# Three reorderings, an edge softmax in columns, and centred output weights for the last normalisation

## The diff under test

The tensor order interleaves `base` with `score` and `qv.1` differently, and the filler counts go from 4, 1, 4, 1 to 2, 5, 1 behind the scores. `rstd.2.2` goes ahead of `split3.2` on ScalarE. `qv.0` issues the four products that need only the high part of the gathered x ahead of the two that need the low part. In the softmax, scores and segment maxima are each transposed to columns of edges, and the subtraction and the exponential are done there on 128 x 16 instead of 8 x 256. W_out is made to have zero mean over its output features, so the last layer's sum has the mean of x, which has been normalised; the last normalisation multiplies by the reciprocal deviation alone, and the squares of block 1 are summed on ScalarE instead of by VectorE's statistics.

```diff
 "tensor":
-        qv.0 base.2 base.3 score qv.1 base.0 base.1 awake.8.4 expcol awake.9.1 dens awake.5.4 share.0 share.1
-        awake.10.1 wout.0 wout.1 scatter""",
+        qv.0 base.2 score base.3 qv.1 base.0 erows mcols base.1 awake.8.2 dens awake.5.5 share.0 share.1 awake.10.1
+        wout.0 wout.1 scatter""",
 "scalar":
-        rowsum.3 w_qv weights g.1 picked t2.0 t2.1 std.0 l2.0 t2.2 t2.3 std.1 l2.1 l2.2 l2.3 rstd.2.0 norm.2.0.0
-        split3.0 norm.2.0.1 split3.1 rstd.2.1 split3.2 rstd.2.2 split3.3 gather.0 qv.0 gather.1 qv.1 exp expand
-        wout.0 wout.1 rstd.3.0 front rstd.3.1 norm.3.0 norm.3.1 store""",
+        rowsum.3 w_qv wmean weights g.1 wzero picked t2.0 t2.1 std.0 l2.0 t2.2 t2.3 std.1 l2.1 l2.2 l2.3 rstd.2.0
+        norm.2.0.0 split3.0 norm.2.0.1 split3.1 rstd.2.1 rstd.2.2 split3.2 split3.3 gather.0 qv.0 gather.1 erow ecol
+        exp qv.1 expand wout.0 wout.1 square rstd.3.0 front rstd.3.1 norm.3.0 norm.3.1 store""",
 "vector":
-        chain.2.2 norm.2.1 split3.1 norm.2.2 split3.2 split3.3 gather.0 leaky gather.1 seg expcol shares expand
-        mix.0 mix.1 wout.0 wout.1 stats.3.0 chain.3.0 stats.3.1 shift.3.0 chain.3.1 norm.3.0 shift.3.1 norm.3.1""",
+        chain.2.2 norm.2.1 split3.1 norm.2.2 split3.2 split3.3 gather.0 leaky gather.1 seg diff shares expand mix.0
+        mix.1 wout.0 wout.1 stats.3.0 chain.3.0 stats.3.1 chain.3.1 norm.3.0 norm.3.1""",
...
+        SQUARED_BLOCK = 1
...
         AWAKE = (...
-                 (5, "exp_col", 0), (0, "bt.0", 0), (4, "loop2", NB - 1),
-                 (2, "seg", 0), (5, "seg", 2), (2, "shares_0", 0))
+                 (5, "diff", 0), (0, "bt.0", 0), (4, "loop2", NB - 1),
+                 (2, "seg", 1), (5, "diff", 0), (2, "shares_0", 0))
...
 # ScalarE
+            def square():
+                ac.wait_ge(pe_done, pe["scatter", SQUARED_BLOCK])
+                for b in range(GB):
+                    ins = A.activation(compared[:, block_of(1 + b)], normed(3, SQUARED_BLOCK, b), ACT.Square,
+                                       scale=D ** -0.5, accum_out=moments[:, SQUARED_BLOCK * GB + b, 1:2])
+                ins.then_inc(act_done, 1)
+
+            def wmean():
+                arrived(ac, "l3")
+                copy(compared[:, 0:D], w_out, scale=-1.0 / D, accum_out=out_mean).then_inc(act_done, 1)
+
+            def wzero():
+                ac.wait_ge(act_done, act["w_out_mean", 0])
+                A.activation(w_out, w_out, ACT.Identity, bias=out_mean, scale=1.0).then_inc(act_done, 1)
+
+            def last_norm(a, b):
+                c = a * GB + b
+                return copy(X[:, a, b, :], normed(3, a, b), scale=rstds[:, c:c + 1])
...
             def front():
-                ac.wait_ge(dve_done, dve["shift.3.0", 0])
-                A.activation(X[:, 0, 0, :], normed(3, 0, 0), ACT.Identity, bias=shift[:, 0:1], scale=rstds[:, 0:1])
+                ac.wait_ge(dve_done, dve["moments.3.0", 0])
+                ac.wait_ge(act_done, act["rstd.3.0", 0])
+                last_norm(0, 0)
...
+            def erow():
+                ac.wait_ge(pe_done, pe["score", 0])
+                ac.wait_ge(dve_done, dve["seg", 0])
+                copy(seg[:, 2, :], ps[0:HR, 3, 0:E]).then_inc(act_done, 1)
+
+            def ecol():
+                ac.wait_ge(pe_done, pe["e_cols", 0])
+                copy(e_col[:, :], ps[:, 2, 0:EB * HR]).then_inc(act_done, 1)
+
             def exp_of():
-                ac.wait_ge(dve_done, dve["seg", 2])
-                A.activation(seg[:, 3, :], seg[:, 2, :], ACT.Exp).then_inc(act_done, 1)
+                ac.wait_ge(dve_done, dve["diff", 0])
+                A.activation(exp_col[:, :], e_col[:, :], ACT.Exp).then_inc(act_done, 1)
...
 # VectorE; in stats_of and chain_of block SQUARED_BLOCK of layer 3 is passed over
-                    ins = V.tensor_scalar(X[:, a, b, :], normed(i, a, b), moments[:, c, 0:1], rstds[:, c:c + 1],
-                                          ALU.subtract, ALU.mult)
+                    if i == 3:
+                        ins = V.tensor_scalar(X[:, a, b, :], normed(i, a, b), rstds[:, c:c + 1], None, ALU.mult)
+                    else:
+                        ins = V.tensor_scalar(X[:, a, b, :], normed(i, a, b), moments[:, c, 0:1], rstds[:, c:c + 1],
+                                              ALU.subtract, ALU.mult)
...
-                dv.wait_ge(dve_done, dve["seg", 1])
-                done(V.tensor_tensor(seg[:, 2, :], scores, seg[:, 1, :], ALU.subtract))
-
-            def expcol():
-                dv.wait_ge(pe_done, pe["exp_col", 0])
-                done(V.tensor_copy(exp_col[:, :], ps[:, 2, 0:EB * HR]))
+            def diff():
+                dv.wait_ge(pe_done, pe["m_cols", 0])
+                dv.wait_ge(act_done, act["e_col", 0])
+                done(V.tensor_tensor(e_col[:, :], e_col[:, :], ps[:, 3, 0:EB * HR], ALU.subtract))
...
 # TensorE
             def qv(side):
+                if side == 0:
+                    for b in range(GB):
+                        pt.wait_ge(act_done, act["gather_hi.0", b])
+                        T.matmul(ps[:, QV_BANK[0] + b, 0:E], wH[:, 0, :], TH[:, b, part], start=True, stop=False)
+                        T.matmul(ps[:, QV_BANK[0] + b, 0:E], wL[:, 0, :], TH[:, b, part], start=False, stop=False)
+                    for b in range(GB):
+                        pt.wait_ge(dve_done, dve["gather_lo.0", b])
+                        done(T.matmul(ps[:, QV_BANK[0] + b, 0:E], wH[:, 0, :], TL[:, b, part], start=False, stop=True))
+                    return
...
-            def expcol():
-                pt.wait_ge(act_done, act["exp", 0])
+            def erows():
+                pt.wait_ge(act_done, act["e_row", 0])
                 for e in range(EB):
-                    last = T.transpose(ps[:, 2, block_of(e, HR)], seg[:, 3, block_of(e)], ident[0:HR, 0:HR])
+                    last = T.transpose(ps[:, 2, block_of(e, HR)], seg[:, 2, block_of(e)], ident[0:HR, 0:HR])
                 done(last)
 
+            def mcols():
+                pt.wait_ge(dve_done, dve["seg", 1])
+                for e in range(EB):
+                    last = T.transpose(ps[:, 3, block_of(e, HR)], seg[:, 1, block_of(e)], ident[0:HR, 0:HR])
+                done(last)
```

More of the change, by code:

```diff
@@ L68 @@
     "gather": [("gather", 2)], "qv.0": [("q_edge", 2)], "qv.1": [("v_edge", 2)], "score": [("score", 1)],
-    "expcol": [("exp_col", 1)], "dens": [("dens", 1)], "share": [("share", 1)], "wout": [("wout", 1)],
+    "erows": [("e_cols", 1)], "mcols": [("m_cols", 1)], "dens": [("dens", 1)], "share": [("share", 1)], "wout": [("wout", 1)],
     "scatter": [("scatter", 4)]}
@@ L78 @@
     "nv": [("nv_hi", 1)], "picked": [("log", 1)], "norm": [("x", 1)], "t2": [("t2_hi", 1)], "std": [("ln1", 1), ("std", 1), ("b_std", 2)], "l2": [("l2", 2)],
+    "square": [("square", 1)], "wmean": [("w_out_mean", 1)], "wzero": [("w_out", 1)],
     "rstd": [("ln", 1), ("rstd", 1)], "split3": [("x3_hi", 1)], "gather": [("gather_hi", 2)], "qv.0": [("q_edge", 2)], "qv.1": [("v_edge", 2)],
-    "exp": [("exp", 1)], "expand": [("shares_1", 1)], "wout": [("wout_hi", 1)]}
+    "erow": [("e_row", 1)], "ecol": [("e_col", 1)], "exp": [("exp_col", 1)], "expand": [("shares_1", 1)], "wout": [("wout_hi", 1)]}
 DVE_STEPS = {
@@ L83 @@
     "chk": [("inexact", 1)], "z": [("z_lo", 1)], "h1": [("h1", 1)], "hlo": [("h1_lo", 1)],
-    "z2": [("z2_lo", 4), ("loop2", 4)], "conv": [("conv2", 1)], "y0": [("y0", 1)], "t1": [("t1_lo", 1)], "stats": [("stats", 2)],
+    "z2": [("z2_lo", 4), ("loop2", 4)], "conv": [("conv2", 1)], "y0": [("y0", 1)], "t1": [("t1_lo", 1)], "stats": [("stats", 2)], "stats.3.0": [("stats", 1)],
     **{f"stats.{i}.{h}": [("stats", 1)] for i in (2,) for h in (1, 2)}, "chain": [("moments", 1)], **{f"chain.1.{h}": [("moments", 1), ("noise", 1)] for h in (0, 1)},
@@ L90 @@
     "t2": [("t2_lo", 1)], "l2": [("l2_sum", 1)], "l2s": [("l2_s", 1)], "l2t": [("l2_all", 1)],
-    "split3": [("x3_lo", 1)], "gather": [("gather_lo", 2)], "leaky": [("leaky", 2)], "seg": [("seg", 3)],
-    "expcol": [("exp_col", 1)], "shares": [("shares", 1)], "expand": [("shares_0", 1)], "mix": [("mix", 1)],
+    "split3": [("x3_lo", 1)], "gather": [("gather_lo", 2)], "leaky": [("leaky", 2)], "seg": [("seg", 2)],
+    "diff": [("diff", 1)], "shares": [("shares", 1)], "expand": [("shares_0", 1)], "mix": [("mix", 1)],
     "wout": [("wout_lo", 1)]}
@@ L191, in build_program @@
         shares = sb("shares", [P, EB * HR])
-        exp_col, mates = sb("exp_col", [P, EB * HR]), sb("mates", [P, EB, E])
+        e_col, exp_col, mates = sb("e_col", [P, EB * HR]), sb("exp_col", [P, EB * HR]), sb("mates", [P, EB, E])
         spread_shares = over("z2L", "spread_shares", [P, EB, GB, HEADS, DH])
@@ L246, in build_program @@
         sig, rowmax, neg_max, exp_sum, recip, unlike = (col(NB) for _ in range(6))
-        mean_col, shift_col, done_col, eps_0, eps_1 = (col() for _ in range(5))
```

(47 more changed lines are left out.)

## What the kernel has to compute

```python
def _layernorm(x, axis=-1, eps=1e-05):
    m = jnp.mean(x, axis=axis, keepdims=True)
    v = jnp.var(x, axis=axis, keepdims=True)
    return (x - m) / jnp.sqrt(v + eps)

def _L3_gnn_ref(H, W_lin, W_val, a, W_out, A0, src, dst):   # 256 edges, 4 heads
    Xq = (H @ W_lin.T).reshape(bt, n, h, dh)
    Xv = (H @ W_val.T).reshape(bt, n, h, dh)
    Qs = Xq[:, src]
    Kt = Xq[:, dst]
    e = jnp.einsum('behd,hd->beh', jax.nn.leaky_relu(Qs + Kt, LRELU_SLOPE), a)
    e = e + jnp.log(A0[src, dst] + EPS)[None, :, None]
    e_t = e.transpose(1, 0, 2)
    m = jax.ops.segment_max(e_t, src, num_segments=n)
    ex = jnp.exp(e_t - m[src])
    denom = jax.ops.segment_sum(ex, src, num_segments=n)
    attn = ex / denom[src]
    Vt = Xv[:, dst].transpose(1, 0, 2, 3)
    Y = jax.ops.segment_sum(attn[..., None] * Vt, src, num_segments=n)
    return Y.transpose(1, 0, 2, 3).reshape(bt, n, d) @ W_out.T
...
x = _layernorm(x + _L2_gnn_ref(...))
x = _layernorm(x + _L3_gnn_ref(x, ...))
```

## Where the time went without the edit

| | |
|---|---|
| time, median of 3 runs | 127.22 us (126.89 to 127.26) |
| the profiled execution: time, span | 127.15 us, 125.3 us |
| spans of the 8 cores | 124.5 to 125.3 us |
| busy PE, DVE, ACT, POOL over the span | 90%, 76%, 55%, 46% |
| granted clock of core 3, 100.0 to 119.4 us | 1.00 |
| last matmul ends, last store is issued, span ends | 119.4, 122.6, 125.3 us |

### Profiler output for the unedited kernel

How to read it: one execution, slowest core, us unless ns; L and a number is a source line. 1 busy time by engine, 2 the same in 40 slices (tenths; PEclk the granted TensorE clock), 3 DMA queues, 4 the chain that set the end, 5 groups by cost and what they waited for, 6 DMA issues and landing times.

```text
span 125.3 us, 2479 instructions; the slowest of 8 cores (124.5 to 125.3 us)
## 1 busy us (share of the span) xinstructions
PE 112.7 (90%) x802; PEld 101.0 (81%) x802; DVE 95.4 (76%) x297; ACT 68.8 (55%) x198; POOL 57.5 (46%) x84
## 2 busy tenths in 40 slices
PE   4997999997999999999999999997989987899900
PEld 4987859995979999999999999996989633578900
DVE  0358998999962796999797969998889975663590
ACT  4339867647692550876593835252885833431261
POOL 6577050484010090724876989689998200000000
PEclk9999999999999999999999999999999999999995
DMA  3989920000000000000000600000000000000004
GB/s 98 235 233 320 284 108 8 3 5 0 0 0 5 0 3 5 0 0 3 5 0 0 173 0 0 0 5 0 0 3 3 0 5 0 0 0 0 0 0 167
DMA packets 2478, 5.23 MB, mean 42 GB/s; under 512 B 288, under 2 KB 928, under 8 KB 2464
## 3 DMA queue, kind: packets, MB, share of 16 engines
q1 hardware_dynamic: 2160, 4.40, 12.3%
q0 software_dynamic: 160, 0.52, 1.5%
q10 hardware_dynamic: 144, 0.13, 0.3%
HBM read 4.53 MB, written 0.52 MB: 40 GB/s over the span
## 4 chain that ended last, share of the span: by engine, by line
PE 54%; DVE 15%; POOL 12%; ACT 6%; DMA 6%; issue 3%; SPq 1%; DVEq 0%
PE ps L1135 14%; PE ps L1325 11%; PE ps L1339 10%; PE ps L1362 8%; DMA x_pack<-in_x_pack 6%; DVE stats L878 3%; POOL gL L441 2%; PE ps L1270 2%; DVE X L913 2%; PE ps L1160 2%; POOL ends_hot L489 1%; POOL mates L500 1%; POOL ends_hot L488 1%; DVE addend L944 1%; PE ps L1250 1%
## 5 line engine op out<-in xcount | busy, mean ns | idle before, releaser
L441 POOL TENSOR_TENSOR gL<-g,gH 128x256 fp32r<-128x256 f32 x21 | 16.2, 799 | 16.9 <-ACT gH L532 16.8
L532 ACT ACTIVATE gH<-g 128x256 fp32r<-128x256 f32 x28 | 11.0, 416 | 13.7 <-DVE g L950 13.4
L1325 PE MATMUL ps<-gH,BTH 128*128 128x256 f32 x128 | 16.9, 285 | 0.0
L1339 PE MATMUL ps<-gL,BTH 128*128 128x256 f32 x128 | 16.7, 283 | 0.0
L1325 PEld LDWEIGHTS ps<-gH,BTH 128*128 128x128 f32 x128 | 15.9, 190 | 0.1
L1339 PEld LDWEIGHTS ps<-gL,BTH 128*128 128x128 f32 x128 | 15.9, 191 | 0.1
L944 DVE SCALAR_TENSOR_TENSOR addend<-g,cols,ps 128x256 f32<-128x256 f32 x32 | 13.2, 469 | 2.2 <-ACT g L532 2.2
L950 DVE SCALAR_TENSOR_TENSOR g<-ps,cols,addend 128x256 f32<-128x256 f32 x28 | 12.0, 478 | 3.5 <-PE ps L1339 3.1
L1362 PE MATMUL ps<-QH,TH 128*128 128x256 f32 (+1 forms) x40 | 11.4, 285 | 0.0
L1362 PE MATMUL ps<-QL,TH 128*128 128x256 f32 (+1 forms) x40 | 11.2, 279 | 0.0
L1362 PE MATMUL ps<-QH,TL 128*128 128x256 f32 (+1 forms) x40 | 11.2, 279 | 0.0
(11 more groups left out here) (275 smaller groups left out, 313.5 us busy)
## 6 DMA issues: line engine op xcount, KB each, us to landing
adj_sb<-in_adj SPq DMA_DIRECT2D x4, 256.0 KB, 6.0
x<-in_x SPq DMA_DIRECT2D x1, 512.0 KB, 9.6
nv<-in_nv_pack SPq DMA_DIRECT2D x1, 512.0 KB, 10.5
l_pack<-in_l_pack SPq DMA_DIRECT2D x1, 512.0 KB, 11.0
x_pack<-in_x_pack SPq DMA_DIRECT2D x1, 384.5 KB, 3.8
x_pack<-in_x_pack SPq DMA_DIRECT2D x1, 256.0 KB, 7.1
w_pack<-in_w_pack SPq DMA_DIRECT2D x1, 256.0 KB, 8.6
out_x<-X SPq DMA_DIRECT2D x1, 256.0 KB, 2.7
```

Of the source, the lines that this page charges most:

```text
L441: G.tensor_tensor(gL[new][:, a], g[new][:, a], raw(gH[new][:, a]), ALU.subtract).then_inc(pool_done, 1)
L532: return A.activation(out_, in_, ACT.Copy, **more)
L1325: T.matmul(wide(a), BTH[:, m, block_of(a)], z[:, m], start=m == 0 and a % 2 == 0, stop=False, skip_group_check=True)
L1339: last = T.matmul(wide(a), BTH[:, m, block_of(a)], zl[:, m], start=False, stop=a % 2 == 1 and m == NB - 1, skip_group_check=True)
```

## On the chip

The edit saved 1.4% of the run time.

The changed kernel takes 125.48 us (median, 125.14 to 125.71) against 127.24 us before (126.89 to 127.26): 1.76 us less, ratio 0.9856 with a 95% interval of 0.9832 to 0.988. The prediction said 125.7 us.

What follows compares the result with a forecast made beforehand. The prediction took one chain across TensorE, ScalarE and VectorE to bound the last 23 us. Terms 0.5 + 0.5 + 0.5 - 0.25 + 0.35 gave 1.6 us, taken as 1.5: 125.7 us, between 125.1 and 126.7 with 8 chances in 10.

Steps and rivals of the forecast that it cites:

- the chain: Last 23 us, behind the third layer: one chain over TensorE, ScalarE and VectorE; each shortened hop should move the end.
- First wait: VectorE idled 0.57 us for the last block's reciprocal deviation while ScalarE split first; turning the order takes off 0.5 us.
- Second wait: Query product stood 0.79 us for the low part; four early matmuls and an earlier score end the score 0.5 us sooner.
- Third wait: Score's end to denominators' start: 3.0 us becomes 2.5, with 2.2 for operations and hand-overs; gain 0.5 us.
- The fifth filler behind the denominators: TensorE's added filler, at 0.29 us each, delays `share`, since four already lasted until the shares were ready: minus 0.25 us.
- The end: Last normalisation: two of eight statistics leave VectorE's queue; last store 0.35 us sooner, ScalarE's three normalisations stay at 1.14 us.
- Centred weights for nothing: Weight centring falls into ScalarE's idle time in the Euler steps and costs nothing.
- The slower way, a falling clock: Fillers shrink from 10 to 8; TensorE's clock halves from 110 us, costing 3 us; slower by over 0.3%: chance 0.05.
- The priced case of 128.6 us: TensorE at half clock from 110 us: roughly 7 us of matmuls cost 3 us more, less the 1.6 gained.

## Looking back

### Why the prediction was right, and which terms it missed

The main cause of the 1.76 us is that four waits, one behind the other in the last 23 us, each became shorter, and that their gains add, since each of them waits for the one before: 0.57, 0.48 and 0.52 us at the first three in the traces, and about 0.49 us of the last one at the end of the span. Undoing the parts one at a time cost 0.52, 0.20, 0.57 and 0.39 us of the median time. That these come to 1.68 us, so near to 1.76, is partly chance: each is good to about 0.25 us, and the median spans of the cores put the four at 0.45, 0.38, 0.62 and 0.41 us, 1.86 of 1.99 us. The traces give the four terms more sharply than the times do. The prediction had the chain and its total right; of its terms, two came out for other reasons than it gave, and one was mostly not there.

**First wait: VectorE waits for a reciprocal deviation.** ScalarE now computes the last block's deviation ahead of another split. The prediction took 0.5 us off an idle time of 0.57. Measured: the gather ends 0.57 us sooner, and with this order alone put back the kernel took 126.00 us, 0.52 more. Right.

**Second wait: the query product waits for the low part, the scores for a copy of x into the sum's banks.** Predicted 0.5 us; the first scan of the scores comes 0.48 us sooner in its interval, about half from the four early matmuls and half from the earlier scores. With the six matmuls together behind the low part again, and both copies of x ahead of the scores, that interval was 3.92 us again, as before, and the time 0.20 us more. Right in the trace; in the median time only part of it shows.

**Third wait: subtraction and exponential of the softmax. Right in size, by two errors that cancel.** Predicted 0.5 us, measured 0.52 from the first scan to the denominators: on 128 x 16 the two operations take 0.17 and 0.21 us, on 8 x 256 0.41 and 0.42. With the rows put back the kernel took 126.05 us, 0.57 more. Columns do it, not the smaller number of fillers: with all the fillers away the stretch took 2.44 us instead of 2.46, and in the row form the fillers held it up by about 0.1 us. But the prediction had 2.2 us for the operations with their hand-overs and 0.3 for two fillers and a copy of x ahead of the denominators. The fillers held up 0.02 us, and the operations with their hand-overs took the 2.44: two scans, the transposes, a subtraction and an exponential come to 2.0 us, and the hand-overs between engines to 0.4 instead of little over 0.1.

**The fifth filler behind the denominators: missed.** The prediction charged it 0.25 us, a full matmul of 512 columns, because four had just lasted until the shares were ready. The stretch grew by 0.09 us. Of that, 0.05 us is the filler: from VectorE's reciprocal to the first matmul on the shares it is 0.99 us with five fillers and 0.94 with four before or with none. ScalarE's part of the spread shares was ready at 113.53 us on core 7, and the matmuls behind the fillers started at 113.60; where no filler stood in the way they started 0.02 us behind it. The other 0.04 us lies ahead of the reciprocal, also with no filler at all, and its cause is open. A filler's recorded duration of 0.28 us is not what it occupies either: the five started at 112.36 us and the next matmuls at 113.60, 0.25 us each. The busy time of a filler was taken for its delay.

**The end: near in what arrives, wrong in the terms.** Predicted: the last store 0.35 us sooner, ScalarE's three normalisations unchanged at 1.14 us. Measured: the last store is issued 0.74 us sooner behind the first statistics. About 0.42 us come from the shorter queue of statistics and aggregations (2.30 to 1.88 us from the first statistics to the last aggregation), 0.05 from ScalarE being free for the last logarithm, and 0.27 from the normalisations themselves, which take 0.87 us. With a bias column of zeros they took 1.14 us again: the price is the bias column, not the mean. The Trainium skill (ScalarE: Activation LUTs, What ACT_TABLE_LOAD costs) says that each per-partition pointer operand adds about 93 ns to an activation; this trace agrees, with 0.46 against 0.37 us.

Of these 0.74 us about 0.49 reach the end. The output leaves in three stores of 256, 128 and 128 KB, and the end came 3.43 us behind the issue of the first one before and 3.50 after, whether the last followed it by 0.70 or by 0.52 us. With the zero bias the last store was issued 0.27 us later and the median span moved by 0.02 us (123.13 to 123.15). The last store's packets began 1.84 to 1.91 us behind the issue of the first in every case, when those of the first two stores were nearly through. So the end follows the issue of the first store, although the last one moves its data last: the gain is that of the first issue, 0.57 us, less 0.07. The prediction reasoned from the issue of the last store and came near only because it had also undersized the arithmetic; that is luck.

**Centred weights for nothing: right.** The chain reaches the last normalisation of the third layer at 101.66 us with them, at 101.72 us before, and at 101.57 us with the last normalisation of before put back and the weights as they were; the cores of one execution lie up to 0.9 us apart there.

**The slower way, a falling clock: it did not come, and its mechanism is real.** The prediction gave a small chance to TensorE falling to half clock, since the change has eight fillers behind the scores instead of ten. The granted clock stayed at 1.00, that is 2.4 GHz, until the last matmul. Without any of the eight it fell to 0.50, 1.2 GHz, on six of eight cores, after idle time of up to 1.05 us ahead of the shares, and the kernel took 126.85 us, 1.37 more, over three quarters of the change's gain. The same eight matmuls took 2.04 us instead of 1.1 at the lower level. The Trainium skill (TensorE: Matmul & The Clock Gate, What's actually happening) puts it that "the default state is throttled, and activity releases the throttle"; these runs agree in that matmuls whose result nobody reads were enough to keep the clock up. The priced case of 128.6 us was too dear: the six cores fell between 112.6 and 115.8 us and not at 110, and five of them for 3.4 us only.

### What to carry to other kernels

Where the work is one chain over several engines, take intervals between the same two events in both traces, over all cores: here they agree to 0.04 us while whole times scatter by 0.5, and their terms add up. Then check each piece of a term and not only its size: an interval of the right length was made here of two wrong pieces. A filler matmul costs what it sticks out past the next operand's arrival, not its duration, and its worth is the clock behind it, which only shows when it is taken out. If several stores end the kernel, look which issue the end follows before paying for an earlier last one.

### What the runs showed of the hardware

- A bias column costs ScalarE 0.09 us in each activation of 128 x 128 that also has a scale column: 0.46 us with zeros in it, 0.37 without it. Three in a row took 1.14 and 0.87 us.
- Summing the squares of a 128 x 128 chunk on ScalarE took 0.28 us and another 0.19 us for reading the accumulator, which is an instruction of its own in the trace.
- The end came about 3.5 us behind the issue of the first of three stores, and moving the issue of the last one by 0.27 us moved it by 0.02. The last store, on another queue and issued 0.52 or 0.70 us behind the first, began to move data 1.84 to 1.91 us behind the first's issue either way.
- Without the fillers the clock of core 5 fell to half around an idle time of 1.05 us that followed 1.06 us of work in 1.40. Cores 4 and 7, with the same program, the same idle time and in the same execution, kept 1.00; the spans differed by 3.1 us (122.3 to 125.4).
